# Attention of a two-layer block, written out without a loop, with second scores two groups behind the first

**Profile.** How to read it: one execution, slowest core, us unless ns; L and a number is a source line. 1 busy time by engine, 2 the same in 40 slices (tenths; PEclk the granted TensorE clock), 3 DMA queues, 4 the chain that set the end, 5 groups by cost and what they waited for, 6 DMA issues and landing times. The chain is left out here.

```text
span 881.8 us, 14380 instructions
## 1 busy us (share of the span) xinstructions
PE 704.4 (80%) x4297; PEld 407.0 (46%) x4328; DVE 564.0 (64%) x1214; ACT 426.3 (48%) x788; POOL 265.4 (30%) x372
## 2 busy tenths in 40 slices
PE   3447999999987999999666689877855577878876
PEld 3224565656554666665356534444532233333332
DVE  4347787877774777772168588444434778888870
ACT  0101667676754666667433222444432236666665
POOL 5403213121210303000154257000014466666440
PEclk9986999999997999999856599998886669999999
DMA  5023231313131222200070011221110000000000
GB/s 111 18 96 108 78 105 59 99 61 102 59 99 36 76 83 79 69 30 2 11 255 1 0 38 53 64 59 50 48 43 12 13 12 24 25 24 21 13 15 24
DMA packets 42605, 47.92 MB, mean 54 GB/s; under 512 B 7008, under 2 KB 35568, under 8 KB 42544
## 3 DMA queue, kind: packets, MB, share of 16 engines
q1 hardware_dynamic: 38000, 42.65, 15.4%
q0 software_dynamic: 2496, 4.42, 1.7%
q10 hardware_dynamic: 2048, 0.05, 0.2%
HBM read 30.83 MB, written 15.88 MB: 53 GB/s over the span
## 5 line engine op out<-in xcount | busy, mean ns | idle before, releaser
L888 DVE TENSOR_REDUCE nmax<-ps 128x4 f32<-128x512 f32 (+2 forms) x192 | 196.4, 1041 | 79.1 <-PE ps L609 40.6
L817 ACT ACTIVATE PR<-ps 128x512 f32<-128x512 f32 x320 | 172.6, 598 | 64.1 <-PE ps L633 41.7
L607 PE MATMUL ps<-Ks,Qs 72*128 72x384 bf16 (+3 forms) x512 | 116.0, 313 | 15.7 <-DMA Ks<-qk_parts 12.4
L629 PE MATMUL ps<-Qs,Ks 75*128 75x512 bf16 (+3 forms) x512 | 111.0, 300 | 9.0 <-issue 7.4
L652 PE MATMUL ps<-PR,Vg 128*32 128x512 f32 (+3 forms) x1024 | 77.7, 445 | 3.6 <-issue 3.6
L1725 PE MATMUL ps<-relu,Wc 128*128 128x512 f32 x128 | 66.8, 628 | 14.3 <-ACT relu L1794 13.7
L609 PE MATMUL ps<-mask,identb 128*128 128x128 bf16 (+1 forms) x322 | 77.3, 240 | 0.0
L607 PEld LDWEIGHTS ps<-Ks,Qs 72*128 72x128 bf16 x512 | 45.3, 101 | 51.2 <-issue 24.5
L1656 POOL DMA_INDIRECT back<-sorted_out,pos_i x32 | 33.7, 1054 | 110.6 <-POOLq L1088 102.1
L629 PEld LDWEIGHTS ps<-Qs,Ks 75*128 75x128 bf16 x512 | 45.0, 98 | 28.2 <-issue 9.0
L652 PEld LDWEIGHTS ps<-PR,Vg 128*32 128x32 f32 x1024 | 31.0, 111 | 47.0 <-issue 41.8
(11 more groups left out here) (268 smaller groups left out, 1431.0 us busy)
## 6 DMA issues: line engine op xcount, KB each, us to landing
Qs<-qk_parts SPq DMA_DIRECT2D x96, 96.0 KB
Ks<-qk_parts SPq DMA_DIRECT2D x96, 96.0 KB
qk_parts<-part SPq DMA_DIRECT2D x16, 384.0 KB, 3.2
sorted_in<-zeros_m SPq DMA_DIRECT2D x4, 660.0 KB, 8.3
tin<-sorted_in SPq DMA_DIRECT2D x40, 66.0 KB, 1.8
sorted_out<-tout SPq DMA_DIRECT2D x20, 128.0 KB, 1.8
x_in<-in_L_attn_x_dram SPq DMA_DIRECT2D x8, 256.0 KB, 2.7
out_dram<-y_out SPq DMA_DIRECT2D x8, 256.0 KB, 2.3
```

The costliest lines, as they stand in the source:

```text
L607: pe.matmul(banks[:, k, j, :], Qs[par][0:STACK, h, ib * P:(ib + 1) * P], Ks[par][0:STACK, h, 0:n], start=(j == 0), stop=False, skip_group_ ...
L629: pe.matmul(bank[:, at:at + T - jb * P], Ks[par][0:MAX_ROW + NPART, h, jb * P:(jb + 1) * P], Qs[par][0:MAX_ROW + NPART, h, jb * P:T], star ...
L817: act.activation(dst, src, ACT.Exp).then_inc(exp_done, 1)
L888: dve.tensor_reduce(dst, banks, AX_X, ALU.max, negate=True).then_inc(max_taken, 1)
```

**Starting point.**

| what | value |
|---|---|
| median of 3 runs (lowest to highest) | 883.25 us (881.26 to 885.95) |
| profiled execution, its own time | 883.53 us |
| span of the profile | 881.8 us |
| granted TensorE clock, mean over the span | 0.897 |
| TensorE busy, share of the span | 704.4 us, 80% |
| VectorE, ScalarE busy | 564.0 us (64%), 426.3 us (48%) |
| stretch 177 to 261 us: TensorE, VectorE, ScalarE busy | 81.36, 64.38, 56.40 of 84.00 us, clock 1.00 |
| stretch 53 to 89 us: TensorE, VectorE, ScalarE busy | 27.48, 27.36, 4.60 of 36.00 us, clock 0.72 |

**Task.**

```python
x = layernorm(x) * (1 + scale) + shift              # by batch, modulation from L0_c
q = split_heads(x @ Wq.T + bq)                      # k, v likewise; 16 heads of 8
q_lr = jnp.einsum('bhtd,hdr->bhtr', q, Wq_lsr)      # k_lr likewise
scores = jnp.einsum('bhir,bhjr->bhij', q_lr, k_lr) / math.sqrt(32)
scores = jnp.where(causal_mask, -jnp.inf, scores)
attn = jax.nn.softmax(scores, axis=-1)
y = jnp.einsum('bhij,bhjd->bhid', attn, v)
x = x + gate * (y @ Wo.T + bo)
```

**Patch.** The loop is gone: all 34 steps, numbered by q, are written out with constants as the values of their waits. In step q the first scores are those of group q, the second scores those of group q - 2, and `pv` that of group q - 3. The maxima of group q - 1 are split, turned, copied and moved in step q, as before one step after the first scores. The projections of a batch still lie in the four steps before its first scores. The turn of a finished batch's y goes to slot 3 of its step and its output projection three steps later to slot 1; the load of x is issued in the step with q % 4 == 2. The last two groups, not the last four, use the ring of six banks for the second scores.

```diff
+    LAG = 2
+    GROUPS = NG * B
-    def x_bank(b, g, u):
-        if isinstance(b, int) and b == B - 1:
-            return WIDE[(N2 * g + u) % len(WIDE)]
+    def x_bank(t, u):
+        if t >= GROUPS - LAG:
+            return WIDE[(N2 * (t - (GROUPS - LAG)) + u) % len(WIDE)]
         return X2[u % 2]
...
-    def all_groups(eng, group):
-        for b in (-1, 0, 1):
-            for g in range(NG):
-                group(b, g, b % 2)
-        with eng.Fori(1, B // 2 - 1) as i:
-            for par in range(2):
-                for g in range(NG):
-                    group(2 * i + par, g, par)
-        for b in (B - 2, B - 1):
-            for g in range(NG):
-                group(b, g, b % 2)
+    def groups(group):
+        for q in range(GROUPS + LAG):
+            group(q)
+    def projected(q):
+        return q // NG + 1 if q // NG + 1 < B else None
+    def yn_batch(q):
+        return (q - 7) // NG if q >= 7 and (q - 7) % NG == 0 else None
+    def out_batch(q):
+        if q == NG * (B - 2) + 8:
+            return B - 2
+        return (q - 10) // NG if q >= 10 and (q - 10) % NG == 0 else None
...
         def _(sp):
-            def group(b, g, par):
-                ahead = lambda n: (b + (g + n) // NG, (g + n) % NG, (par + (g + n) // NG) % 2)
-                if g == 0 and within(b + 2, 2):
-                    load_x(b + 2, par)
-                if g == 3 and within(b + 2, 0):
-                    store_parts(b + 2, par)
-                if within(ahead(5)[0], 0):
-                    load_qk(*ahead(5))
-                if within(ahead(3)[0], 0):
-                    move_nm(*ahead(3))
+            def group(q):
+                nb, g1 = projected(q), q % NG
+                if g1 == 2 and nb and nb + 1 < B:
+                    load_x(nb + 1)
+                if g1 == 3 and nb:
+                    store_parts(nb)
+                if q + 1 < GROUPS:
+                    load_qk(q + 1)
+                if 0 <= q - 1 < GROUPS:
+                    move_nm(q - 1)
...
         def _(pe):
+            def slot(q, n):
+                nb, g1 = projected(q), q % NG
+                if n == 0 and 0 <= q - 1 < GROUPS:
+                    turn_maxima(q - 1)
+                if n == 2 and q - LAG - 1 >= 0:
+                    turn_y(q - LAG - 1)
+                if nb and g1 == 0 and n == 1:
+                    turn_x(nb)
+                if nb and g1 == 0 and n == 3:
+                    turn_xn(nb)
+                if nb and g1 == 1 and n in (1, 3):
+                    project(nb, n // 3)
+                if nb and g1 == 3 and n == 1:
+                    project_v(nb)
+                if n == 3 and yn_batch(q) is not None:
+                    turn_yn(yn_batch(q))
+                if n == 1 and out_batch(q) is not None:
+                    output(out_batch(q))
...
                 for kind in ORDER:
                     if kind == "1":
-                        if within(b + 1, 0):
-                            unit1(b + 1, g, 1 - par, u1)
+                        if q < GROUPS:
+                            unit1(q, u1)
                         u1 += 1
                     elif kind == "2":
-                        if within(b, 0):
-                            unit2(b, g, par, u2)
+                        if q >= LAG:
+                            unit2(q - LAG, u2)
                         u2 += 1
                     elif kind == "P":
-                        if within(b if g else b - 1, 0):
-                            pv(NG * b + (g - 1), (g - 1) % 2)
+                        if q - LAG - 1 >= 0:
+                            pv(q - LAG - 1)
```

More of the change, by code:

```diff
@@ L440, in one @@
     def one(b):
-        return slice(b, b + 1) if isinstance(b, int) else bass.ds(b, 1)
-    def within(b, lo, hi=B - 1):
-        return not isinstance(b, int) or lo <= b <= hi
-    def all_groups(eng, group):
-        for b in (-1, 0, 1):
-            for g in range(NG):
-                group(b, g, b % 2)
-        with eng.Fori(1, B // 2 - 1) as i:
-            for par in range(2):
-                for g in range(NG):
-                    group(2 * i + par, g, par)
-        for b in (B - 2, B - 1):
-            for g in range(NG):
-                group(b, g, b % 2)
+        return slice(b, b + 1)
+    def groups(group):
[9 more added lines that the diff above has]
+        return (q - 10) // NG if q >= 10 and (q - 10) % NG == 0 else None
     with nc.Block() as block:
@@ L464, in _, with load_x, store_parts @@
         def _(sp):
[L465 to L471, removed]
+            def load_x(b):
+                sp.wait_ge(xt_filled, b - 1)
+                sp.wait_ge(xn_ready, b - 1)
+                sp.wait_ge(x_loaded, 16 * b)
+                sp.dma_start(x_in[b % 2][:], a["L0_attn_x"][b].rearrange("(n p) f -> p n f", p=P)).then_inc(x_loaded, 16)
             def store_part(k, par):
                 sp.dma_start(parts_out[par][k].rearrange("s r t -> r s t"), part[:, k, :, :]).then_inc(parts_stored, 16)
[L477 to L480, removed]
+            def store_parts(b):
+                sp.wait_ge(split_chain, 2 * SPLITS * (b + 1))
+                wait(sp, qk_loaded, LOADS * NG * (b - 1))
                 for k in range(2):
-                    store_part(k, par)
+                    store_part(k, b % 2)
             def load_slots(k, g, par):
@@ L491, in load_slots, with load_qk, move_nm @@
                     sp.dma_start((Qs, Ks)[k][par][rows, heads, :].rearrange("r h t -> r (h t)"), src).then_inc(qk_loaded, 16)
[L493 to L499, removed]
-                for k in range(2):
[L501 to L507, removed]
-            def group(b, g, par):
-                ahead = lambda n: (b + (g + n) // NG, (g + n) % NG, (par + (g + n) // NG) % 2)
-                if g == 0 and within(b + 2, 2):
-                    load_x(b + 2, par)
-                if g == 3 and within(b + 2, 0):
-                    store_parts(b + 2, par)
-                if within(ahead(5)[0], 0):
-                    load_qk(*ahead(5))
-                if within(ahead(3)[0], 0):
-                    move_nm(*ahead(3))
+            def load_qk(t):
+                b, g = divmod(t, NG)
+                if b >= 2:
+                    sp.wait_ge(s2_filled, N2 * (t - 2 * NG + 1))
+                sp.wait_ge(parts_stored, 32 * (b + 1))
+                sp.wait_ge(qk_loaded, LOADS * t)
+                for k in range(2):
+                    load_slots(k, g, b % 2)
+            def move_nm(t):
+                b, g = divmod(t, NG)
+                sp.wait_ge(nm_copied, t + 1)
+                wait(sp, nm_moved, 16 * t)
+                sp.dma_start(Qs[b % 2][MAX_ROW:MAX_ROW + NPART, g * HG:(g + 1) * HG, :], nmT[g % 2][:]).then_inc(nm_moved, 16)
+            def group(q):
[8 more added lines that the diff above has]
+                    move_nm(q - 1)
             for k in range(2):
@@ L525, in _ @@
                 load_slots(k, 0, 0)
-            all_groups(sp, group)
+            groups(group)
         @block.gpsimd
@@ L556, in split @@
                 n = SPLITS * (2 * b + k)
-                wait_apart(pool, full_ready, 2 * b + k + 1, passed)
-                if within(b, 1):
-                    wait_apart(pool, parts_stored, 32 * b, passed)
+                pool.wait_ge(full_ready, 2 * b + k + 1)
+                wait(pool, parts_stored, 32 * b)
                 pool.tensor_copy(part[:, k, 0, :], full[k][:]).then_inc(split_chain, 1)
-                wait_apart(pool, split_chain, n + 1, passed)
+                pool.wait_ge(split_chain, n + 1)
@@ L562, in split, with spread_v @@
                 pool.tensor_tensor(rest[k][:], full[k][:], part[:, k, 0, :], ALU.subtract).then_inc(split_chain, 1)
-                wait_apart(pool, split_chain, n + 2, passed)
+                pool.wait_ge(split_chain, n + 2)
                 pool.tensor_copy(part[:, k, 1, :], rest[k][:]).then_inc(split_chain, 1)
-                wait_apart(pool, split_chain, n + 3, passed)
+                pool.wait_ge(split_chain, n + 3)
                 pool.tensor_tensor(part[:, k, 2, :], rest[k][:], part[:, k, 1, :], ALU.subtract).then_inc(split_chain, 1)
[L568 to L573, removed]
+            def spread_v(t):
+                b, g = divmod(t, NG)
+                pool.wait_ge(v_copied, b + 1)
+                wait(pool, pv_done, t - 1)
@@ L574, in spread_v, with group @@
                 pool.tensor_copy(Vg[g % 2][:, :, :, 0:DH],
-                                 V[par][:, :, g * HG * DH:(g + 1) * HG * DH].rearrange("p n (h d) -> p n h d", h=HG)
+                                 V[b % 2][:, :, g * HG * DH:(g + 1) * HG * DH].rearrange("p n (h d) -> p n h d", h=HG)
                                  ).then_inc(vg_ready, 1)
-            def group(b, g, par):
-                if within(b, 0):
[L580 to L584, removed]
+            def group(q):
+                nb, g1 = projected(q), q % NG
+                if q >= LAG:
+                    spread_v(q - LAG)
```

(199 more changed lines are left out.)

26 lines of the change are left out of this document (12 added, 14 removed).

**Forecast.** TensorE was taken to bound the kernel where the change acts. Fill 17.1 + loop 10 + drain 14.8 - two full steps 21.4 = 20.5 us gain, less about a microsecond, gave 863.5 us, range 858 to 870 us.

**After the run.** Run time went down by 2.4%.

The kernel after takes 861.88 us (median of 4 runs, 859.89 to 864.37) against 883.1 us before (4 runs beside it): a ratio of 0.9758, 95% interval 0.9721 to 0.9796, or 21.2 us less. The profiled execution took 862.64 us, with a span of 860.6 us. TensorE is busy for 701.2 us of it, where it was 704.4 us before: it has the same work, and stands still less.

The account below looks back on a forecast made before the run.

Parts of the forecast that it names:

- The loop, 10 us: At the loop's turn, where TensorE stands for 7.40 us: the turn costs about 10 us, gone when written out.
- The fill, 17.1 us: At the start, steps of first scores alone: the first second score comes with step 2, 17.1 us earlier.
- the deduction of about a microsecond: In the first full steps: about a microsecond off the gain for a lower clock and side work moved from the drain.
- Drain and full steps: At the end, two steps of second scores alone instead of four save 14.8 us; two more full steps cost 21.4 us.
- The strongest way to the other side: Maxima wanted after one step, not three: a move of 6.1 us would cost 1.1 us in 30 steps, about 896 us.

**Why the prediction was right in the total, and where its terms were off.**

- **Outcome and main cause.** Forecast were 863.5 us and a gain of about 20 us; measured are 861.88 us and 21.2 us. The main cause is that TensorE, which is busy nearly all of a full step (one with first and second scores), no longer stands where the loop jumps back, and that two steps instead of four do first scores alone, and two instead of four second scores alone. With all that follows the attention cut away, the kernel took 445.81 us, with its loop written out 434.58 us, and with the distance of two groups as well 427.68 us: 11.2 us for the loop, 6.9 us for the distance.
- **The loop, 10 us: right in mechanism, a little small.** The forecast was that the turn of the loop costs about 10 us and that it is gone with the loop. At the jump back TensorE stood for 7.40 us with no other engine's work to wait for, while three packets of the instruction queue came in; the jump itself lasted 4.79 us there, and 0.05 to 0.06 us on the other engines. The next 5.70 us ran at half clock, and ScalarE's copies of two successive groups' y were 20.64 us apart instead of 10.3. With one iteration and no jump back, the attention took as long as with everything written out (318.10 and 318.11 us from first to last copy of y). The Trainium skill, "Runtime: NRT & Kernel Launch", section "Instruction fetch mechanics", says that a taken branch to code outside the window already fetched must wait for a DMA fetch of the target. The trace agrees, with the long jump and the three packets beside it. Not counted in the forecast was what the loop costs away from its turn, about 0.4 us in each of four batches: a batch of four full steps took 43.9 us inside the loop and 43.47 us written out, with a wait of TensorE on VectorE of 1.1 us instead of 0.6 in it.
- **The fill, 17.1 us: came, and was partly given back.** The first second score was to come 17.1 us earlier, as two steps of first scores alone are gone; it came 89.41 - 71.23 = 18.2 us earlier. But one step failed, the deduction of about a microsecond for a lower clock in the first full steps and side work moved there. The stretch from 75.3 to 87.5 us ran at a granted clock of 0.58, and from the first second score to the first copy of y it was 16.4 us, where it was 12.4 before. So this term is 4.0 us in the profiled execution. It is not the same in every execution: in one of the attention alone TensorE had its full clock there and the time was 422.5 us; in five others, without a trace, it was 427.25 to 428.97 us.
- **Drain and full steps: right.** Steps of second scores alone were put at 7.4 us; by the copies of y the last four took 432.00 - 401.96 = 30.0 us before, the last two 412.66 - 396.83 = 15.8 us now, so 14.2 us went, against 14.8 forecast. Full steps were put at 10.7 us; 27 of them now take 386.84 - 97.87 us, 10.7 each, so the two more that there are cost 21.4 us as forecast.
- **The moved side work: of little weight.** With the turn of y and the output projection in their old slots the kernel took 860.60 us, two runs near 857 and two near 864; from the first to the last copy of y it was 0.7 us longer (325.73 against 325.06 us).
- **The strongest way to the other side did not happen.** The maxima had to arrive within 5 us of their copy or cost 1.1 us in each of 30 steps; in the trace TensorE is not seen to wait for that move. With second scores three groups behind, without a loop and with the old slots, the kernel took 864.07 us, half way between two groups (860.60) and four (866.62), and a batch of four full steps was equally long in all three (43.47 or 43.48 us).
- **The sum from the trace:** 18.2 (fill) + 12.1 (loop) + 14.2 (drain) - 21.4 (two full steps) - 4.0 (clock) = 19.1 us, and the last copy of y came 432.00 - 412.66 = 19.3 us earlier. The small terms that were missed, loop and clock, had opposite signs; that they nearly cancel is luck.
- **What stays open.** In whole kernels the loop written out is worth 16.2 us, 5 us more than in the attention alone, and the full change 21.2 against 18.1. So about 3 us of the measured gain do not show in the attention, the only part that the forecast counted, and that the total came within 1.6 us is in part luck. The expert stage behind the attention, whose code is the same, varies by more than that: it took 91.9 us before and 90.3 after, both at a granted clock of 0.87, and 84.3 to 89.0 in four other kernels without a jump back, at 0.96 to 0.90, each in one profiled execution. Whether the change has a part in that clock or it varies by itself was not tried. Why the lower clock falls where it does in the first steps is open too.

**What to carry to other kernels.**

Where one engine is full in the steady steps, read the fill, the drain and the turns of loops for what that engine does not do there; a shorter pipeline is worth the steps that are not full, less the full steps that replace them. A loop can cost at its turn what no wait of its steps shows, here 10.3 us at the one jump back: look for an "issue" gap there, and for the clock in the stretch behind it. When a difference is smaller than what an unchanged stage varies by, cut that stage away and time what is left. And look at every single time, not at the median alone: a kernel whose runs fall into two groups needs a trace that says which group it shows.

**What the runs showed of the hardware that was not expected.**

- The same attention steps had their lower clock in different places in different executions, and its price hung on the place. At a granted clock of 0.72 from 53.0 to 71.2 us, with full clock behind, the first copy of y came at 83.3 us (the attention alone, and the kernel with the side work in its old slots); at 1.00 there and 0.58 from 75.3 to 87.5 us it came at 87.60 us (the kernel after). Between the two stretches TensorE stood for VectorE's split of the maxima about equally long in all three, 1.39, 1.20 and 1.45 us, so that pause alone does not decide it.
- One and the same jump back lasted 4.79 us on TensorE and 0.05 to 0.06 us on each of the other four engines.
- The turn of y and the output projection, moved to other steps on a full TensorE, changed 0.7 us from the first to the last copy of y.
- A loop with a single iteration showed no cost at entry or exit (318.10 us from the first to the last copy of y, 318.11 without a loop).
